# Reading an expert's weight address once instead of twice in a mixture-of-experts pipeline

**Trace summary.** The page is one execution under the profiler, slowest core; times in us unless marked ns, Lnnn a source line. Parts: engine busy times, 40 slices in busy tenths (PEclk is TensorE's granted clock), DMA queues, the critical chain, the costliest instruction groups (busy, mean ns, idle before and its releaser), DMA issues.

```text
span 489.1 us, 15233 instructions
## 1 busy us (share of the span) xinstructions
PE 438.3 (90%) x4428; PEld 381.4 (78%) x4428; DVE 391.4 (80%) x1327; ACT 276.7 (57%) x802; POOL 308.6 (63%) x529
## 2 busy tenths in 40 slices
PE   7898999999999999898999888798999999999960
PEld 3568888888888788787888777587899999888850
DVE  7547788888888888889899787679876767898964
ACT  5355666666666566566666653454566656555630
POOL 6843458878788787876878865764344444454550
PEclk9999999999999999999999999999999999999995
DMA  6252453323323333223343324545344445879727
GB/s 207 78 161 73 137 165 88 117 86 92 104 86 112 89 91 104 81 89 100 89 118 86 88 83 105 160 155 150 99 131 121 131 125 167 271 244 294 255 98 258
DMA packets 55514, 64.62 MB, mean 132 GB/s; under 512 B 9599, under 2 KB 49034, under 8 KB 55434
## 3 DMA queue, kind: packets, MB, share of 16 engines
q1 hardware_dynamic: 44602, 42.59, 31.2%
q0 software_dynamic: 6480, 16.85, 9.7%
q10 hardware_dynamic: 4352, 4.20, 2.5%
HBM read 32.73 MB, written 23.14 MB: 114 GB/s over the span
## 4 chain that ended last, share of the span: by engine, by line
PE 41%; POOL 27%; issue 15%; DVE 13%; DMA 2%; ACT 1%; POOLq 1%; DVEq 0%; ACTq 0%; SPq 0%
POOL sorted_rows L545 8%; PE bank L1368 8%; PE bank L1369 7%; PE bank L1370 7%; PE bank L1609 4%; POOL r_qk L501 3%; POOL we_l L493 3%; POOL ct_l L487 2%; POOL rstd L501 2%; POOL row L530 2%; PE bank L1641 1%; PE bank L1642 1%; PE bank L1429 1%; PE bank L1631 1%; PE bank L1630 1%
## 5 line engine op out<-in xcount | busy, mean ns | idle before, releaser
L617 POOL DMA_INDIRECT expert_out<-probs,late x71 | 72.5, 1021 | 78.9 <-ACT probs L803 74.5
L545 POOL DMA_INDIRECT sorted_rows<-row,place_i x64 | 69.1, 1080 | 33.4 <-POOL row L537 15.6
L1368 PE MATMUL bank<-we_h,xt_h 128*128 x142 | 52.0, 366 | 2.5 <-DVE xt_l L1278 2.3
L708 ACT ACTIVATE probs<-bank 128x1024 f32<-128x1024 f32 x32 | 32.8, 1026 | 23.4 <-PE bank L1482 21.5
L791 ACT ACTIVATE xn<-bank 128x176 f32<-128x176 f32 x71 | 22.6, 318 | 41.4 <-PE bank L1370 41.4
L1369 PE MATMUL bank<-we_l,xt_h 128*128 x142 | 45.9, 324 | 0.0
L1370 PE MATMUL bank<-we_h,xt_l 128*128 x142 | 45.8, 322 | 0.0
L1288 DVE SCALAR_TENSOR_TENSOR probs<-xn,late,bank 128x128 f32<-128x128 f32 x71 | 24.4, 344 | 20.6 <-ACT xn L791 20.4
L501 POOL TENSOR_TENSOR rstd<-veps,half_neg 128x1 f32<-128x1 f32 x64 | 36.7, 573 | 5.3
L935 DVE TENSOR_REDUCE bank<-bank 128x16 f32<-128x1024 f32 x32 | 39.1, 1223 | 1.1 <-PE bank L1417 1.1
L803 ACT COPY probs<-bank 128x256 f32<-128x256 f32 x71 | 26.5, 373 | 18.9 <-PE bank L1642 16.7
(11 more groups left out here) (237 smaller groups left out, 1596.4 us busy)
## 6 DMA issues: line engine op xcount, KB each, us to landing
late<-sorted_rows SPq DMA_DIRECT2D x71, 129.0 KB, 2.2
we_f<-w_exp SPq DMA_DIRECT2D x32, 152.0 KB, 2.6
v_bd<-v_sb SPq DMA_DIRECT2D x128, 34.0 KB
ctx_in<-ctx_t SPq DMA_DIRECT2D x32, 128.0 KB, 2.7
qp<-q_hl SPq DMA_DIRECT2D x128, 32.0 KB
x<-x SPq DMA_DIRECT2D x3, 1024.0 KB, 5.9
row<-expert_out SPq DMA_DIRECT2D x6, 512.0 KB, 5.1
qp<-expert_out SPq DMA_DIRECT2D x4, 512.0 KB, 4.3
```

What stands on the lines that cost most here:

```text
L545: pool.indirect_dma_start(sorted_rows, bass.IndirectOffsetOnAxis(ap=place_i[:, t.slot // 2, k, t.par:t.par + 1], axis=0), row[:, k, t.slot ...
L617: pool.indirect_dma_start(expert_out, bass.IndirectOffsetOnAxis(ap=hs(r)[:, D:D + 1].bitcast(U32), axis=0), y_sb[:, r % YRING, :], None, b ...
L1368: pe.matmul(dst, a_h, b_h, start=start, stop=False)
```

**Starting point.**

| | before |
|---|---|
| median of 3 runs | 491.39 us |
| lowest and highest run | 489.05 and 491.95 us |
| span of the profiled execution | 489.1 us |
| time of the chain on PE / POOL / issue / DVE | 41% / 27% / 15% / 13% |
| TensorE busy | 438.3 us (90%) |
| VectorE busy | 391.4 us (80%) |
| GpSimd busy | 308.6 us (63%) |
| ScalarE busy | 276.7 us (57%) |

**Task.**

```python
logits = jnp.einsum('th,eh->te', x, gate_w)
probs = jax.nn.softmax(logits, axis=-1)
topw, sel = jax.lax.top_k(probs, TOP_K)
topw = topw / jnp.sum(topw, axis=-1, keepdims=True)
combine = jnp.zeros((T, E)).at[jnp.arange(T)[:, None], sel].add(topw)
gate_up = jnp.einsum('th,eoh->eto', x, w1)
g, u = jnp.split(gate_up, 2, axis=-1)
act = jax.nn.silu(g) * u
expert_out = jnp.einsum('eti,ehi->eth', act, w2)
out = jnp.einsum('eth,te->th', expert_out, combine)
```

**Modification.** Every down projection takes the address from `found`, at the position two turns earlier in the ring. For r = 0 and 1 these are `found[10]` and `found[11]`, which were filled two turns before and belong to the same slot. Twelve turns are concerned: 12, 13, 24, 25, 36, 37, 48, 49, 60, 61, 72 and 73. The matmuls and their waits stay as they are.

```diff
             if not static or 0 <= i - 3 < NSLOT:
-                down(i - 3, (r - 3) % 2, found[r - 2] if r >= 2 else weights_of(i - 3), not gates)
+                down(i - 3, (r - 3) % 2, found[(r - 2) % RING], not gates)
```

**Forecast.** TensorE was taken to set the pace in the slot stage. Eight ring reads (0.8 to 1.6 us) and the end (0.3 us) gave 1.1 to 1.9, say 1.5 us: 491.4 - 1.5 = 489.9 us, range 487.0 to 492.0 us.

**After the run.** The kernel needs nearly the same time, 0.36% less.

| | before | after |
|---|---|---|
| median of 22 runs | 491.35 us | 489.70 us |
| lowest and highest run | 489.05 and 494.98 us | 486.97 and 491.6 us |
| span of the profiled execution | 489.1 us | 486.5 us |
| instructions | 15233 | 15197 |

The ratio after to before is 0.9964, with a 95% interval of 0.9947 to 0.9982: a gain of about 1.8 us, between 0.9 and 2.6 us. The 36 instructions that are gone are twelve reads of three instructions each.

What follows compares the result with a forecast made beforehand.

Steps and rivals of the forecast that it cites:

- Its mechanism: Slot stage, 300 to 480 us: TensorE sets the pace, and its sequencer reaches the end only through small gaps between matmuls.
- the cost of a read: Eight second reads in the rings between: 0.1 to 0.2 us each, 0.8 to 1.6 us together.
- the yardstick: Turn 61 with two reads, 2.43 us, against one-read turns 62 and 63, 2.23 us on average: at most about 0.2 us.
- The further discount: A second read is worth perhaps half of 0.2 us; matmuls already queued hide the rest.
- The list of issue gaps: Ahead of L1609, 300 to 480 us: 4.6 us of TensorE idle time in 13 gaps, put down to issue.
- The prediction's rival: Gaps ahead of L1609 come from instruction fetch or the first read; nothing gained, one or two more 0.9 us gaps: about 492.5 us.
- The floor of 486.8 us: The time if all 4.6 us of issue gaps ahead of L1609 were due to the second reads.
- Turns 12 and 13: Their two reads fall where TensorE waits for VectorE's xt_l; nothing was counted for them.
- The end: Reads of turns 72 and 73, ahead of the last down projections: 0.3 us taken of 0.48 us of issue.

**Why the prediction was right, and which sizes were off.**

The main cause of the gain is that TensorE's sequencer is held for 0.59 us by a read of a weight address, of which a turn of the slot stage can hide about 0.30 us beside the read that it has anyway. Taking away the second read gives the rest, about 0.3 us a turn, back. This was shown with a second read put into each of the turns 16 to 49 of the changed kernel, which cost 9.8 us, 0.29 us for each read, and with the same reads in turns 50 to 70, which cost 5.7 us, 0.27 us each. It is the time held that counts: with just as many instructions in turns 16 to 49, but register operations without a load, which held the sequencer 0.42 us, the cost was 3.4 us, and with the load alone, also 0.42 us, it was 3.8 us.

**The forecast as a whole.** 489.9 us were predicted and 489.7 us measured; the gain was put at 1.5 us, and 1.65 us is the difference of the medians, with an interval of 0.9 to 2.6 us by the ratio. Its mechanism, that TensorE's sequencer reaches the end through small gaps between matmuls, was the right one. That the number came out so close is in part luck: its largest term, the cost of a read, was too small by about half, and the measured gain is smaller than the parts seen in the traces add up to.

**The size of a read was too small.** The prediction gave 0.1 to 0.2 us for each of the eight second reads between turns 24 and 61. In the traces before and after, the six in turns 24 to 49 gave 2.05 us, 0.34 us each. The two in turns 60 and 61 come to 0.54 us at the 0.27 us that a read put into the late turns cost; in the traces turn 60 agrees, with 2.38 us before and 2.05 to 2.06 us in the four kernels without a second read there, while turn 61 took 2.03 to 2.55 us in those four and shows nothing by itself. In all it is 2.6 us where 0.8 to 1.6 us were forecast. What failed is the yardstick. Turn 61 was compared with the average of turns 62 and 63, 2.23 us, as turns of one read; but turn 63 was itself lengthened, to 2.41 us, by a load of 0.68 us at its end. The normal turn of one read, seen in most turns between 17 and 47, takes 2.04 us, and against it turns 24 and 25, with 2.26 and 2.50 us, show a cost of 0.22 and 0.46 us. The further discount, that queued matmuls hide part of a read, was double: the hidden part was already missing from the difference of the turns.

**The list of issue gaps was the wrong place for a bound.** The prediction took 4.6 us of gaps put down to issue as the most that could be won. Yet from 351 to 421 us the list of before holds only 0.5 us of them, while the six second reads in that stretch cost 2.05 us: in turn 25 the list shows 0.16 us where the distance between two matmuls grew by 0.33 us, as their listed durations overlap. And 3.0 us of gaps are still there in the kernel after from 420 to 466 us, since they come from the first read of a turn, which stays. The prediction's rival had said this of the gaps, and of most of them it was so; its conclusion, that nothing is gained, was not. The floor of 486.8 us, worked out from these gaps, held by chance.

**Turns 12 and 13 were rightly counted as next to nothing.** The prediction put nothing down for their two reads, as TensorE waits for VectorE there. These waits remain at 2.3 us in all, and turns 12 and 13 took 5.76 us before, 5.62 us after and 5.56 to 5.71 us in the four other kernels without second reads there.

**The end was nearly right.** 0.3 us were forecast for the reads ahead of the last two down projections, from a row of 0.48 us of issue that belongs to the last but one. From the third last down projection to the last it took 3.21 us before and 2.98 to 2.99 us in all five kernels without these reads. From the scatter behind the one to the scatter behind the other, which is what the end follows, it took 3.28 us before and 3.00 to 3.01 us in the five: 0.27 us. After the change GpSimd, issuing scatter after scatter, sets the pace there, and the chain that ended last no longer runs through the last two down projections.

**What stays open.** The parts add up to 2.05 + 0.54 + 0.27 = 2.9 us, over the top of the measured interval of 0.9 to 2.6 us. The costs by time, 0.29 and 0.27 us a read, give 6 x 0.29 + 2 x 0.27 + 0.27 = 2.55 us, just within it but above the measured 1.65 to 1.8 us. Each trace is one execution, and the start of the slot stage alone lies between 306.5 and 309.4 us in the six of them, so the rest can't be placed.

The Trainium skill, Perfetto Trace Analysis, section Sequencer Loop, says that the sequencer pushes engine instructions into a queue and executes control instructions itself. The trace agrees: while the load of 503 ns in turn 25 of the kernel before ran, from 368.18 to 368.68 us, matmuls went on starting 0.16 us apart, at 368.26, 368.41 and 368.57 us; the only idle time that the timeline lists from there to 370.2 us stands ahead of the first matmul of turn 26, at 370.15 us.

**What to carry to other kernels.**

An address that is already in a register should be kept there rather than read again: a checked read held TensorE's sequencer for 0.59 us, and in turns of 2.04 us one read was hidden where two were not. Whether such work is on the path is read from the distance between the starts of the same matmul in neighbouring turns, not from the list of idle gaps, and the baseline should be the normal turn of the stage, taken from many turns, rather than the one next door. When a saving seems to vanish in a later stage, putting many copies of the cost into that stage tells more surely than two single traces whether it is lost or only unseen. Here 21 reads cost 5.7 us in a stretch where two of them had left no mark.

**What the runs showed of the hardware that was not expected.**

The same load of four bytes changes its duration with the stage. The lines of the view of line 1617 of the kernel after, for the register loads from 351 to 418 us:

```profile
L1617 PEldq TENSOR_LOAD <-square x25: 296/301/308, 366.9 to 416.0; - x25
L1617 PEldq TENSOR_LOAD <-late x7: 295/299/309, 352.5 to 364.8; - x7
```

and from 420 to 465 us, where the loads and stores of the final sums run beside the slots:

```profile
L1617 PEldq TENSOR_LOAD <-square x20: 297/452/962, 420.3 to 463.3; - x20
```

There the median is 452 ns and the longest 962 ns. The slow loads come mostly in every second turn, so the median changes with the execution: in the same stretch of the kernel before it is 308 ns, with a longest load of 1168 ns. The first matmul of the next turn starts about 0.06 us behind the end of such a read. These are the issue gaps of 3.0 us that are left, one read a turn or not. What slows the loads is not known. The page of the kernel after has the DMA engines busy for 7 to 9 tenths in the slices of this stretch and for at most 6 tenths in those ahead of it, but that is only a coincidence in time. The checks of the bounds, 151 ns of register operations and 18 ns of assertion, are not free either: without them the second read held the sequencer 0.42 in place of 0.59 us and cost 0.11 in place of 0.29 us a turn, although its load had grown from 0.30 to 0.42 us.
